# A graph attention and a sequence block over eight batches: another order of the calls on GpSimd, ScalarE, TensorE and VectorE

## The diff under test

The bodies of the functions stay as they are, but for a wait in `residual` on a result of VectorE itself. What changes is the order of the calls in all four programs, in the start, the steady turn and the drain. On GpSimd, `take_mlp_params` goes from behind the second `rstd_of`, where `label_weights` of the next turn followed it, to the head of the turn, and `take_s5_params` and `take_gate` move up. On ScalarE `keep_y2` and `load_gelu_table` move up, on TensorE `mlp_up(uc, 3)` goes ahead of `s5_out`, and `own_features` behind the last `mlp_down`. At the start, `condT`, `wselfq` and `rows` are loaded first in ScalarE's queue and `cri` later, and TensorE has other work between the parts of the first batches.

```diff
@@ -539,17 +539,17 @@
                     .then_inc(gdu_ready, 1)
 
             def turn(un, ua, ub, uc):
+                take_mlp_params(ub)
                 label_weights(ua)
+                take_s5_params(ub)
                 rstd_of(ub, 0)
-                take_s5_params(ub)
                 x_parts(un)
                 value_blocks(ua)
+                take_gate(uc)
                 skip_term(ub)
                 probabilities(ua, 0)
-                take_gate(uc)
                 probabilities(ua, 1)
                 rstd_of(ub, 1)
-                take_mlp_params(ub)
 
             def first_steps():
 
@@ -617,50 +617,50 @@
             key_blocks(0)
             input_scales()
             value_blocks(0)
+            probabilities(0, 0)
             label_weights(1)
-            probabilities(0, 0)
             probabilities(0, 1)
-            x_parts(2)
+            take_s5_params(0)
             value_blocks(1)
-            take_mlp_params(0)
+            low_quarter("w2", 0)
             rstd_of(0, 0)
-            take_s5_params(0)
+            label_weights(2)
             skip_term(0)
             probabilities(1, 0)
-            low_quarter("w2", 0)
+            take_gate(0)
+            low_quarter("w2", 1)
+            x_parts(2)
             probabilities(1, 1)
-            label_weights(2)
+            take_mlp_params(0)
+            low_quarter("w2", 2)
             rstd_of(0, 1)
+            take_s5_params(1)
+            rstd_of(1, 0)
+            skip_term(1)
+            low_quarter("w2", 3)
+            x_parts(3)
+            probabilities(2, 0)
+            take_mlp_params(1)
+            probabilities(2, 1)
+            rstd_of(1, 1)
             value_blocks(2)
-            rstd_of(1, 0)
-            take_s5_params(1)
-            low_quarter("w2", 1)
-            take_mlp_params(1)
-            skip_term(1)
...
@@ -759,24 +759,24 @@
             def turn(un, ua, ub, uc):
                 gelus(uc, 0)
                 features_high(ua)
+                keep_y2(uc)
                 s5_input(ub)
                 features_full(ua)
                 queries(ua, 0)
                 gelus(uc, 1)
+                queries(ua, 1)
                 additive(ua)
-                queries(ua, 1)
                 gelus(uc, 2)
                 tokens_high(un)
                 exponentials(ua, 0)
-                keep_y2(uc)
                 exponentials(ua, 1)
                 gelus(uc, 3)
+                transposed(ua, 0)
+                transposed(ua, 1)
+                mlp_output(uc)
+                load_gelu_table(ub)
+                mlp_input(ub)
                 label_float(un)
-                transposed(ua, 0)
-                mlp_output(uc)
-                transposed(ua, 1)
-                mlp_input(ub)
-                load_gelu_table(ub)
 
             def high_part(name):
                 whole, part_h, _ = split[name]
@@ -812,88 +812,88 @@
                 act.activation(bwT[:].rearrange("p k q -> p (k q)"), ps[:, PROB, 0:KT * P], ACT.Copy)\
                     .then_inc(bwt_copied, 1)
 
-            act.dma_start(cri[:], dram["c_ri"]).then_inc(s_cri, 16)
+            act.dma_start(condT[:], dram["condT"]).then_inc(s_cond, 16)
+            act.dma_start(wselfq[:], dram["wselfq"]).then_inc(s_wselfq, 16)
+            act.dma_start(rows[:], dram["rows"]).then_inc(s_rows, 16)
+            tokens_high(0)
+            high_part("wself")
             act.dma_start(lbias[:], dram["lbias"].broadcast_to([P, L + 1])).then_inc(s_small, 16)
             act.dma_start(small[:], dram["small"]).then_inc(s_small, 16)
-            act.dma_start(rows[:], dram["rows"]).then_inc(s_rows, 16)
-            act.dma_start(condT[:], dram["condT"]).then_inc(s_cond, 16)
-            act.dma_start(wselfq[:], dram["wselfq"]).then_inc(s_wselfq, 16)
-            high_part("wself")
-            tokens_high(0)
             own_keys()
+            act.dma_start(bout_rows[:], dram["bout"].broadcast_to([GR, D * F])).then_inc(s_bout, 16)
+            keys(0)
+            features_high(0)
             high_part("wq")
+            keys(1)
             tokens_high(1)
-            keys(0)
-            keys(1)
-            act.dma_start(bout_rows[:], dram["bout"].broadcast_to([GR, D * F])).then_inc(s_bout, 16)
-            features_high(0)
+            act.dma_start(cri[:], dram["c_ri"]).then_inc(s_cri, 16)
+            features_full(0)
+            label_float(0)
             turn_tables()
-            label_float(0)
             act.dma_start(bri[:], dram["b_ri"]).then_inc(s_bri, 16)
...
@@ -1143,16 +1143,16 @@
                 mlp_up(uc, 2)
                 scores(ua, 0)
                 scores(ua, 1)
+                mlp_up(uc, 3)
                 s5_out(ub)
                 mlp_down(uc, 0, ua)
-                mlp_up(uc, 3)
-                own_features(ua)
+                mlp_down(uc, 1, ua)
                 s5_transposes(ub)
-                mlp_down(uc, 1, ua)
                 prob_transposes(ua, 0)
                 mlp_down(uc, 2, ua)
+                prob_transposes(ua, 1)
                 mlp_down(uc, 3, ua)
-                prob_transposes(ua, 1)
+                own_features(ua)
                 ln_transposes(ub, 1)
                 mlp_transposes(uc)
                 attend(ua, 0)
@@ -1232,61 +1232,61 @@
             key_features()
             rowsums(0)
             features(0)
+            condition_part(0)
             keys(0)
-            condition_part(0)
             keys(1)
             values(0)
+            queries(0, 0)
+            queries(0, 1)
+            modulations(0, NMOD // 4)
+            additive(0)
             values(1)
-            queries(0, 0)
+            scores(0, 0)
+            modulations(NMOD // 4, NMOD // 2)
+            scores(0, 1)
             rowsums(1)
-            modulations(0, NMOD // 4)
-            queries(0, 1)
-            additive(0)
-            modulations(NMOD // 4, NMOD // 2)
-            scores(0, 0)
...
             scores(1, 1)
+            s5_weights()
             ln_transposes(0, 0)
             s5_in(0)
+            prob_transposes(1, 0)
+            own_features(1)
+            attend(1, 0)
+            s5_out(0)
+            prob_transposes(1, 1)
+            s5_transposes(0)
+            attend(1, 1)
+            additive(2)
             rowsums(2)
-            prob_transposes(1, 0)
-            s5_out(0)
-            own_features(1)
-            s5_transposes(0)
-            prob_transposes(1, 1)
-            attend(1, 0)
-            attend(1, 1)
-            ln_transposes(0, 1)
             features(2)
...
@@ -1406,6 +1406,7 @@
             def residual(u):
 
                 dve.wait_ge(attended, u + 1)
+                waited(dve, y2_ready, u)
                 dve.wait_ge(s_x, 16 * u + 16)
                 dve.scalar_tensor_tensor(out=y[:], in0=bank(FEAT, NT, F), scalar=0.0, in1=x[:], op0=ALU.max,
                                          op1=ALU.add).then_inc(y_ready, 1)
@@ -1479,9 +1480,9 @@
                 dve.tensor_tensor(res[:], bank(B7, NT, F), y2_kept[:], ALU.add).then_inc(res_ready, 1)
 
             def turn(un, ua, ub, uc):
-                nonzero(ua)
                 statistics(ub, 0)
                 aggregate(ub, 0)
+                nonzero(ua)
                 normalize(ub, 0)
                 features_low(ua)
                 gelu_low(uc, 0)
@@ -1491,17 +1492,17 @@
                 shift(ua, 0)
                 shift(ua, 1)
                 sums(ua, 0)
+                gelu_low(uc, 2)
                 gated(ub)
                 sums(ua, 1)
-                gelu_low(uc, 2)
                 s5_residual(ub)
                 statistics(ub, 1)
                 gelu_low(uc, 3)
                 aggregate(ub, 1)
                 label_counts(un)
                 normalize(ub, 1)
+                mlp_low(ub)
                 result(uc)
-                mlp_low(ub)
                 residual(ua)
 
             def low_part(name):
@@ -1616,74 +1617,74 @@
                 dve.wait_ge(s_const, 16)
                 weight_step(dve.tensor_scalar(turn_sin[:], rot[:, 1], sign, None, ALU.mult))
 
-            s5_out_weights()
+            condition_rows()
             bias_rows()
+            nonzero_keys()
             low_part("wself")
-            condition_rows()
-            nonzero_keys()
             dve.memset(kbd[:, 1], 0.0).then_inc(kbd_cleared, 1)
             x_parts(0)
+            nonzero(0)
             label_counts(0)
-            nonzero(0)
             turn_tables()
+            features_low(0)
+            low_part("wq")
             label_constants()
-            low_part("wq")
+            values(0)
+            label_biases(0)
+            label_counts(1)
+            s5_out_weights()
+            x_parts(1)
             signed_sines()
-            x_parts(1)
-            features_low(0)
-            values(0)
             values(1)
-            label_biases(0)
+            shift(0, 0)
+            s5_weights()
+            sums(0, 0)
```

(252 more changed lines are left out.)

## The program it belongs to

```python
def attention(v, q, adj):                                    # 8 batches, 256 nodes, 256 features
    q_exp = where(v.sum(-1) == 0, 0.0, q)
    feat = concatenate([v, q_exp]) @ W_self.T + b_self
    out = feat
    for d in range(2):                                       # the labels and their transpose
        A = (adj if d == 0 else swapaxes(adj, 1, 2))[:, :, :20, :]
        qh, kh = heads(feat @ Wq[d].T + bq[d]), heads(feat[:, :20] @ Wk[d].T + bk[d])   # 16 heads
        aff = where(A.sum(-1) > 0, qh @ kh / sqrt(16), -9e15) + A @ w_bias + b_bias
        out += heads_out(softmax(aff) @ feat[:, :20], Wout[d]) + bout[d]
    return v + relu(out)

def sequence(y, t):
    shift_a, scale_a, gate_a, shift_ff, scale_ff, gate_ff = split(t @ Wm + bm, 6)
    u = ln(y) * (1 + scale_a) + shift_a
    xs = associative_scan(complex, Lam_bar, u @ B_bar.T)     # 64 states over 256 rows
    y = y + gate_a * (2 * real(xs @ C.T) + D_diag * u)
    scale_c, shift_c = split(t @ Wc + bc, 2)
    m = (ln(y) * (1 + scale_c) + shift_c) * (1 + scale_ff) + shift_ff
    return y + gate_ff * (gelu(m @ W1 + b1) @ W2 + b2)       # 256 -> 1024 -> 256

result = sequence(attention(x, cond, labels), cond)
```

## Where the time went without the edit

| | before |
|---|---|
| time, median of 3 runs | 277.68 us (277.21 to 277.71) |
| the profiled execution: time, span | 279.12 us, 277.3 us |
| busy TensorE, matmul (weight load) | 246.3 us, 89% (231.7 us, 84%) |
| busy VectorE | 210.4 us, 76% |
| busy ScalarE | 173.8 us, 63% |
| busy GpSimd | 103.7 us, 37% |
| mean granted clock of TensorE | 0.974 of full speed |
| one steady turn | 28.0 us, four of them from 104.2 to 216.3 us |
| load of `wselfq` | issued sixth in ScalarE's queue at 3.04 us (each issue 0.36 to 0.54 us), landed 6.52 us later |

### Its profile

One profiled execution on the slowest core, in us unless ns is written; L12 is line 12 of the kernel. 1 busy time (PEld: TensorE's weight loads), 2 busy tenths in 40 slices (PEclk: granted clock), 3 DMA queues, 4 the chain that ended last, 5 costly groups with the idle time before them and its releaser, 6 DMA issues.

```text
span 277.3 us, 5140 instructions
## 1 busy us (share of the span) xinstructions
PE 246.3 (89%) x1854; PEld 231.7 (84%) x1854; DVE 210.4 (76%) x430; ACT 173.8 (63%) x317; POOL 103.7 (37%) x178
## 2 busy tenths in 40 slices
PE   0697997965899989998999899989998999989994
PEld 0393997853789989998999899989998999979893
DVE  0387489788979958997799779986998799687330
ACT  3026564454388965986498649964996678546581
POOL 5762634535350744174108410841085313321000
PEclk9999997976899999999999999999999999999999
DMA  6967367531221025232323222323210200010001
GB/s 174 416 232 260 90 179 260 143 90 43 67 54 38 2 76 153 49 80 67 80 52 80 67 79 53 80 65 81 57 38 1 78 0 2 1 38 2 14 25 40
DMA packets 21979, 23.65 MB, mean 85 GB/s; under 512 B 12657, under 2 KB 17266, under 8 KB 21570
## 3 DMA queue, kind: packets, MB, share of 16 engines
q1 hardware_dynamic: 20992, 22.34, 27.8%
q10 hardware_dynamic: 962, 0.98, 1.1%
HBM read 18.30 MB, written 4.72 MB: 83 GB/s over the span
## 4 chain that ended last, share of the span: by engine, by line
PE 47%; DVE 31%; ACT 6%; issue 4%; SPq 3%; DMA 3%; POOL 3%; ACTq 1%; POOLq 0%; DVEq 0%
PE ps L924 8%; PE ps L926 8%; PE ps L925 8%; PE ps L1050 6%; DVE ln L1429 4%; PE ps L1063 3%; DVE gl_l L1474 3%; DVE soft L1396 3%; DVE smax L1394 3%; PE ps L1072 3%; DMA stage<-in_wselfq 2%; SPq L365 2%; DVE ssum L1402 2%; DVE bu L1437 2%; DVE bu L1447 2%
## 5 line engine op out<-in xcount | busy, mean ns | idle before, releaser
L741 ACT ACTIVATE late<-ps,small 128x256 f32<-128x256 f32 x64 | 26.8, 471 | 19.6 <-PE ps L926 19.5
L924 PE MATMUL ps<-gl_h,w_h 128*128 128x256 f32 x128 | 38.0, 297 | 1.0 <-DVE gl_l L1474 1.0
L924 PE MATMUL ps<-m_h,w_h 128*128 128x256 f32 x128 | 37.0, 289 | 0.9 <-DVE m_l L1469 0.9
L926 PE MATMUL ps<-gl_h,w_l 128*128 128x256 f32 x128 | 36.2, 282 | 0.0
L925 PE MATMUL ps<-gl_l,w_h 128*128 128x256 f32 x128 | 36.1, 282 | 0.0
L926 PE MATMUL ps<-m_h,w_l 128*128 128x256 f32 x128 | 35.7, 279 | 0.0
L925 PE MATMUL ps<-m_l,w_h 128*128 128x256 f32 x128 | 35.7, 279 | 0.0
L503 POOL TENSOR_TENSOR soft<-soft,srec 128x640 f32<-128x640 f32 x16 | 21.6, 1353 | 25.5 <-DVE srec L1404 25.5
L924 PEld LDWEIGHTS ps<-gl_h,w_h 128*128 128x128 f32 x128 | 24.4, 190 | 2.3 <-DVE soft L1396 1.2
L1474 DVE TENSOR_TENSOR gl_l<-late,gl_h 128x512 fp32r<-128x512 f32 x32 | 22.1, 697 | 5.5 <-ACT gl_h L744 5.5
L924 PEld LDWEIGHTS ps<-m_h,w_h 128*128 128x128 f32 x128 | 24.1, 188 | 1.5 <-issue 1.4
(11 more groups left out here) (206 smaller groups left out, 720.5 us busy)
## 6 DMA issues: line engine op xcount, KB each, us to landing
adj<-in_adj SPq DMA_DIRECT2D x8, 440.0 KB, 3.3
vo<-label_values SPq DMA_DIRECT2D x8, 320.0 KB
xT<-in_xT SPq DMA_DIRECT2D x8, 256.0 KB, 2.8
late<-in_wmod SPq DMA_DIRECT2D x1, 2048.0 KB, 8.0
x<-in_x SPq DMA_DIRECT2D x8, 256.0 KB, 3.2
stage<-in_w SPq DMA_DIRECT2D x2, 1024.0 KB, 6.3
out<-res SPq DMA_DIRECT2D x8, 256.0 KB, 3.1
vo_rows<-vo SPq DMA_DIRECT2D x32, 56.0 KB, 2.0
```

The lines of the kernel that those rows point to most:

```text
L741: act.activation(gl[:, k], bank((PROB, B7)[q % 2], 2, N)[:, k % 2], ACT.Gelu_apprx_tanh, bias=b12[:, k:k + 1]).then_inc(gelu_s, 1)
L924: pe.matmul(out, wh, xh, start=first, stop=False, skip_group_check=True)
L926: return pe.matmul(out, wl, xh, start=False, stop=last, skip_group_check=True)
```

## Measured

The kernel now needs 3.2% less time.

| | before | after |
|---|---|---|
| time, median | 277.69 us (277.21 to 278.10, 4 runs) | 269.50 us (267.07 to 272.18, 4 runs) |
| ratio of the times, 95% interval | | 0.9676 [0.9609, 0.9743] |
| the profiled execution: time, span | 279.12, 277.3 us | 267.07, 265.2 us |
| start, up to the first steady turn | 103.92 us | 96.53 us |
| the four steady turns | 112.17 us (28.04 each) | 106.44 us (26.61 each) |

The ratio makes 0.0324 x 277.69 = 9.0 us; it leaves out the execution of 272.18 us, which counts as slow, and so is more than the 8.2 us between the medians. The four turns gave 5.73 us, the start of the profiled execution 7.4 us, and the drain lost 1.0 us.

The account below looks back on a forecast made before the run. The prediction took TensorE to bound the steady turns, busy 27.07 of 28.00 us. Its terms, 3.7 (turns) + 2 (first load) + 1.5 (scan wait), with the drain zero, sum to 7.2 us, so 270.5 us, range 267 to 275.5.

Parts of the forecast that it names:

- The term of the turns: Four steady turns: each gains only TensorE's idle time, 28.00 - 27.07 = 0.93 us; four turns give 3.7 us.
- the operation named: Steady turn, GpSimd: a parameter copy waiting for the MLP input, put ahead of the label product, starts it after the norm.
- The sum for a slower end: TensorE waits for label bias, probability or weight part: half a microsecond lost per turn, 2 us at start, 281.5 us; slower 0.11.
- The main cause: Steady turn: second norm's VectorE pair takes 2.44 us beside GpSimd's label product, 0.74 without; parted, the norm ends 1.7 us sooner.
- a turn gains only what TensorE idles, 28.00 - 27.07 = 0.93 us: Steady turn: the norm's 1.7 us exceeds TensorE's wait, so the gain is limited to its idle time, 0.93 us.
- nothing else in the turn can gain: Steady turn: once the 0.93 us of idle time is gone, TensorE is full and no further gain is possible.
- its 2 + 1.5 us: Start: 2 us from the load TensorE first waits for, 1.5 us from attention of batch 1 filling the scan wait.
- the load that TensorE first waits for: Start: 9.7 us wait; load moves from sixth to second in queue, four issues of about 0.45 us sooner; counted 2 us.
- filling the wait for the scan's output: From 48 to 76 us: attention of batch 1 goes into the 3.9 us scan wait; counted 1.5 us, VectorE being busy.
- The drain, counted as zero: Drain, behind the last steady turn: counted as zero gain or loss.

## Afterwards

### Why the prediction was right

The forecast was 270.5 us, in a range of 267 to 275.5, and faster; the time is 269.50 us, 9.0 us less by the ratio. The direction and the sum held. The term of the turns was too small, the start was not made up as counted, the drain was not zero, and what holds the label product was not the operation named. (The sum for a slower end is 277.7 + 4 x 0.5 + 2 = 281.7 us and not 281.5, which changes nothing.)

**The main cause held.** The forecast said that VectorE's second layer norm is slow because GpSimd's label product runs beside it, and that the new order parts the two. That is the main cause of the gain: 1.25 us in each of four turns, 5.0 of the 9.0 us, as measured in the kernel before with only the parameter copy on GpSimd and the label cast on ScalarE moved, after which the product runs behind the norm. The pair of operations went from 2.44 to 0.73 us and a steady turn from 28.04 to 26.61 us. Adding a product of the same 1.92 us directly behind the rstd of the changed kernel made the turn 27.96 us, and adding it behind the norm left it at 26.62 us. So what the change is worth in its turns is where a long GpSimd operation lies, not how much GpSimd does.

**What keeps the product away last is not what I named.** I took the parameter copy at the head of the turn, which waits for the MLP input. With that copy alone put back behind the rstd the turn stayed at 26.61 us, because the cast of the labels on ScalarE, which the change also moved behind the MLP input, lets the product go only 3.6 us after the norm. The diff has both moves; I followed GpSimd's own order and not the producer on ScalarE. Either seems to be enough, since in the changed kernel the copy, too, ran only at 149.35 us and the norm ended at 146.60; the copy without the cast was not run.

**The term of the turns was too small: 3.7 us forecast, 5.7 measured.** The step that failed is "a turn gains only what TensorE idles, 28.00 - 27.07 = 0.93 us", and with it "nothing else in the turn can gain": a turn gained 1.43 us. Recorded busy time was read as work. The ends of matmuls in the trace are modelled and overlap the next start, so a short wait leaves no gap: the turn now holds the same matmuls in 26.61 us, all of it busy. Most of what was hidden lies at the norm itself. TensorE's timeline from the last transposes of the probabilities (L1021) over those of the norm (L1063) to the next work (L1128), in the kernel before and then with only the copy and the cast moved:

```profile
155.18 0.71 PE L1021 MATMUL ps<-const,soft 128*128 128x128 f32 x5
156.81 0.76 PE L1063 MATMUL ps<-const,ln 128*128 128x128 f32 x4 [0.93 <-DVE ln L1429]
157.41 0.60 PE L1128 MATMUL ps<-const,late 128*128 128x128 f32 x4
```

```profile
153.24 0.71 PE L1021 MATMUL ps<-const,soft 128*128 128x128 f32 x5
153.79 0.60 PE L1063 MATMUL ps<-const,ln 128*128 128x128 f32 x4
154.22 0.60 PE L1128 MATMUL ps<-const,late 128*128 128x128 f32 x4
```

From the first start to the last are 2.23 us and then 0.98. The difference of 1.25 us is all that these two calls gain in a turn; 0.93 us of it shows as idle time, and in 0.32 us TensorE counts as busy. A second hidden wait is at the first down projection, which needs the first softmax shift (the timeline of TensorE and VectorE before, in one turn):

```profile
145.52 1.03 PE L1080 MATMUL ps<-late,cw 128*128 128x256 f32 x4
...
145.55 0.82 DVE L1396 TENSOR_TENSOR soft<-ps,smax 128x640 f32<-128x640 f32 x1
...
146.43 0.39 PE L924 MATMUL ps<-gl_h,w_h 128*128 128x256 f32 x1
```

and after, where an up projection lies ahead of the scan's output:

```profile
138.05 1.02 PE L1080 MATMUL ps<-late,cw 128*128 128x256 f32 x4
138.72 0.47 PE L924 MATMUL ps<-gl_h,w_h 128*128 128x256 f32 x1
```

From the first start to the second are 0.91 us before and 0.67 after: 0.24 us of wait in which TensorE counts as busy. With only the copy and the cast moved this step still takes 0.92 us and the turn 26.8 us, so all other orders in the turn together bring 0.2 us, about as much as this step. The Trainium skill, "Perfetto Trace Analysis", section "Identifying the Most-Contended Engine", says that matmul busy time is not a good measure of how close one is to the roofline. The trace agrees that it misleads, here by showing too much: 27.11 us busy before for work that took 26.61 us.

**The start came out near its 2 + 1.5 us, but not from these two parts.** By difference it gave about 4.3 us. I had counted 2 us for the load that TensorE first waits for, and 1.5 us for filling the wait for the scan's output. Moving the three first loads alone gave 1.9 us (0.8 to 3.1): the first matmul came 5.4 us sooner, but the next load, `const`, then came last, and the row sums came only 1.65 us sooner. Putting the whole old order of the loads back into the changed kernel cost about 4.6 us (1.4 to 7.7), and its row sums came 4.64 us later. So the loads may carry all of the start. For the rest of the new order nothing is then left: the changed kernel with the old loads took 4.4 us less than the kernel before (3.1 to 5.7), of which its turns gave 5.7 us and its drain lost 0.9, so its start was about 0.5 us slower (between 1.7 slower and 0.8 faster). The scan's wait of 3.9 us did go down to 0.4, but TensorE's waits for the softmax products on GpSimd rose from 1.4 to 3.5 us, all of it ahead of the turns. That 2 and 1.5 add up to nearly what was measured is luck.

**The drain, counted as zero, lost 1.0 us**, 0.4 us of TensorE's waits for ScalarE's MLP output having become 1.8. That was read from the trace and not tested.

**The contention itself.** With the added product directly behind the rstd, at 147.80 to 149.72 us, VectorE's pair that began at 147.87 ended at 150.19: it took 2.32 us and not 0.73, and ended 0.47 us behind the product, about the 0.41 us of one of its two operations. The Trainium skill, "SBUF — State Buffer", section "Who interferes with whom", states that GpSimd and a VectorE instruction that uses the port pair shared with it exclude each other for a whole instruction, and that the order of issue decides who is held. The trace agrees on the size. No run here shows which port it is.

### What to carry to other kernels

Look at the longest recorded duration of a VectorE operation beside its median (the norm's were 2.12 and 0.41 us), and see what GpSimd ran then; the remedy is an order, and the same work 1 us later was free. When an operation is to be kept out of a place, find the last of its releasers on all engines; here, putting another one back changed nothing. An engine that the trace shows as busy throughout may still hold short waits, so count a gain from the starts of its instructions and not from busy time.

### What the runs showed of the hardware

- Ahead of its first record the row of the granted clock doesn't tell TensorE's pace. In the changed kernel the matmuls of 256 columns from 13.38 us on start every 0.12 us; with the parameter copy put back, where the start is the same program, they start every 0.21 us. The row says 1.00 from 13 to 16 us in both, but the trace's first record of the clock lies at 12.74 us in the one and at 17.70 us in the other, and the row is filled up with 1.00 ahead of it. In the kernel before it lies at 17.03 us, and the starts are 0.21 us apart up to 17.04 and 0.12 behind. 0.21 us is the pace of the lower of the two levels (1.2 and 2.4 GHz): matmuls of the same line start 0.21 us apart from 60.11 us on in the kernel before, at a granted clock of 0.50. Timeline of TensorE in the changed kernel, then in the one with the copy put back:

```profile
13.38 0.28 PE L941 MATMUL ps<-x_l,ones_r 128*128 128x256 f32 x1
13.50 0.28 PE L941 MATMUL ps<-x_h,ones_r 128*128 128x256 f32 x1
13.61 0.28 PE L941 MATMUL ps<-x_l,ones_r 128*128 128x256 f32 x1
15.15 0.40 PE L961 MATMUL ps<-nz,qw 128*128 128x256 f32 x2
```

```profile
13.59 0.42 PE L941 MATMUL ps<-x_l,ones_r 128*128 128x256 f32 x1
13.80 0.41 PE L941 MATMUL ps<-x_h,ones_r 128*128 128x256 f32 x1
14.01 0.41 PE L941 MATMUL ps<-x_l,ones_r 128*128 128x256 f32 x1
16.79 0.63 PE L961 MATMUL ps<-nz,qw 128*128 128x256 f32 x2
```

  The condition product (L961) thus came 1.6 us later, and the first steady turn 5.2 us later (101.69 against 96.53 us). At the row sums of batch 1 it was 2.1 us behind (34.32 against 32.23 us). Later it ran at a granted clock of 0.50 for 10.2 us (from 55.2 us on), the changed kernel for 6.8 us (from 53.7). How much of the 5.2 us is the clock stays open.
- The time of one program went with its mean granted clock. In a series of seven executions of the kernel before, three with 0.988 took 275.84 to 277.06 us and four with 0.974 took 279.12 to 280.44; in another of thirteen, the one with 0.988 took 276.01 and the two with 0.974 took 278.80 and 279.33.
- A load that is moved ahead can make another one late: with `condT`, `wselfq` and `rows` first and `cri`, `lbias` and `small` right behind, the next load that TensorE needs, `const` (217 KB, of another queue), took 6.9 us to land and kept it waiting for 3.47 us. In the changed kernel, which issues those last three later, it took 4.5 us and kept TensorE waiting for 0.52.
